# A gated transformer layer on one core: the first batch's y + gate * broadcast is summed by VectorE and turned once by TensorE

### Which function is being tuned?

```python
y = layernorm(x)                                   # per token
thought = layer_norm(y)[:, -1, :] @ agg_w + agg_b  # one row per batch
for _ in range(4):
    t = layer_norm(thought)
    thought = thought + gelu(t @ d1_w + d1_b) @ d2_w + d2_b
broadcast = (thought @ bc_w + bc_b)[:, None, :]
gate = sigmoid(y @ gate_w + gate_b)
out = y + gate * broadcast
return x + tanh(g_ffn) * layer_norm(out)           # per token, over the 512 features
```

### What does the change do?

For batch 0, VectorE no longer builds DIAG. It computes GT * BT + YT in place in GT, chunk by chunk (`mix`), and TensorE transposes the sum once; `fin_y` of batch 0 is gone. The other batches are computed as before. The code also has a GpSimd form of the sum (`MIX_POOL`), which is empty here. The waits that stood in `fin_y` move to `fin_bank`, which counts the uses of the banks.

```diff
 PE_ORDER
-    gate.3.3.2.0 gate.3.3.3.0 deep.4.0 deep.4.1 gate.3.3.0.1 fold.4.0 fold.4.1 gate.3.3.1.1 deep.5.0 deep.5.1
-    fin_y.0.0 fold.5.0 fold.5.1 gate.3.3.2.1 fin_y.0.1 gate.3.3.3.1 fin_g.0.0 fin_y.0.2 fin_g.0.1 fin_g.0.2 fin_y.0.3
-    fin_g.0.3 fin_y.1.0 fin_g.1.0 fin_y.1.1 fin_g.1.1 ...
+    gate.3.3.2.0 gate.3.3.3.0 deep.4.0 deep.4.1 gate.3.3.0.1 fold.4.0 fold.4.1 gate.3.3.1.1 deep.5.0 deep.5.1 fold.5.0
+    fold.5.1 gate.3.3.2.1 gate.3.3.3.1 fin_g.0.0 fin_g.0.1 fin_g.0.2 fin_g.0.3 fin_y.1.0 fin_g.1.0 fin_y.1.1 fin_g.1.1
...
 DVE_ORDER
-    shift.3 t1.3 th.4 sigmoid.2 bt diag.0 sigmoid.3 diag.1 osums.0 centre_o.0.0 ostats.0 centre_o.0.1 centre_o.0.2
+    shift.3 t1.3 th.4 sigmoid.2 bt mix.0.0 mix.0.1 mix.0.2 mix.0.3 sigmoid.3 diag.1 osums.0 centre_o.0.0 ostats.0
...
+            def mix(b, c):
+                dve.wait_ge(sigmoid_ready, b + 1)
+                dve.wait_ge(bt_ready, 1)
+                dve.scalar_tensor_tensor(out=GT[b][:, c], in0=GT[b][:, c], scalar=BT[:, c, b:b + 1], in1=YT[b][:, c],
+                                         op0=ALU.mult, op1=ALU.add).then_inc(mix_ready[b], 1)
...
+            def fin_bank(b, j):
+                n = fin_at[fin_key(b, j)]
+                if n == 1:
+                    pe.wait_ge(bt_ready, 1)
+                if n == 4:
+                    pe.wait_ge(read["gate"], C * B)
+                before = fin.before[fin_key(b, j)]
+                if before:
+                    pe.wait_ge(centred_ready, J * before[1] + before[2] + 1)
+                return ps[fin.bank[fin_key(b, j)]]
...
             def fin_g(b, j):
-                pe.wait_ge(sigmoid_ready, b + 1)
-                pe.wait_ge(diag_ready[b], 1)
-                for c in range(C):
-                    ins = pe.matmul(ps[fin.bank["fin_y", b, j]][:, c * P:(c + 1) * P], GT[b][:, c, j * P:(j + 1) * P],
-                                    DIAG[:, b, c], start=False, stop=True, skip_group_check=True)
+                if b in MIXED:
+                    pe.wait_ge(mix_ready[b], C)
+                    dst = fin_bank(b, j)
+                    for c in range(C):
+                        ins = pe.transpose(dst[:, c * P:(c + 1) * P], GT[b][:, c, j * P:(j + 1) * P], IDENT[:])
+                else:
+                    pe.wait_ge(sigmoid_ready, b + 1)
+                    pe.wait_ge(diag_ready[b], 1)
+                    for c in range(C):
+                        ins = pe.matmul(ps[fin.bank[fin_key(b, j)]][:, c * P:(c + 1) * P], GT[b][:, c, j * P:(j + 1) * P],
+                                        DIAG[:, b, c], start=False, stop=True, skip_group_check=True)
                 ins.then_inc(ready["fin_g"], 1)
```

More of the change, by code:

```diff
@@ L72 @@
     fold.3.0 fold.3.1 gate.3.2.3.1 sum.5 wide.3.0 sumsq.5 wide.3.1 turn_h.3.0 gate.3.3.0.0 turn_h.3.1 gate.3.3.1.0
-    gate.3.3.2.0 gate.3.3.3.0 deep.4.0 deep.4.1 gate.3.3.0.1 fold.4.0 fold.4.1 gate.3.3.1.1 deep.5.0 deep.5.1
-    fin_y.0.0 fold.5.0 fold.5.1 gate.3.3.2.1 fin_y.0.1 gate.3.3.3.1 fin_g.0.0 fin_y.0.2 fin_g.0.1 fin_g.0.2 fin_y.0.3
-    fin_g.0.3 fin_y.1.0 fin_g.1.0 fin_y.1.1 fin_g.1.1 fin_y.1.2 fin_y.1.3 fin_y.2.0 fin_g.1.2 fin_g.1.3 fin_g.2.0
-    fin_y.2.1 fin_g.2.1 fin_y.2.2 fin_y.2.3 fin_y.3.0 fin_g.2.2 fin_g.2.3 fin_g.3.0 fin_y.3.1 fin_g.3.1 fin_y.3.2
-    fin_g.3.2 fin_y.3.3 fin_g.3.3""")
+    gate.3.3.2.0 gate.3.3.3.0 deep.4.0 deep.4.1 gate.3.3.0.1 fold.4.0 fold.4.1 gate.3.3.1.1 deep.5.0 deep.5.1 fold.5.0
+    fold.5.1 gate.3.3.2.1 gate.3.3.3.1 fin_g.0.0 fin_g.0.1 fin_g.0.2 fin_g.0.3 fin_y.1.0 fin_g.1.0 fin_y.1.1 fin_g.1.1
+    fin_y.1.2 fin_y.1.3 fin_y.2.0 fin_g.1.2 fin_g.1.3 fin_g.2.0 fin_y.2.1 fin_g.2.1 fin_y.2.2 fin_y.2.3 fin_y.3.0
+    fin_g.2.2 fin_g.2.3 fin_g.3.0 fin_y.3.1 fin_g.3.1 fin_y.3.2 fin_g.3.2 fin_y.3.3 fin_g.3.3""")
 ACT_ORDER = steps_of("""
@@ L110 @@
     shift.1 t1.1 th.2 lhs.4 centre.4 squares.4 thb.2 var.4 shift.2 t1.2 th.3 lhs.5 centre.5 squares.5 var.5 thb.3
-    shift.3 t1.3 th.4 sigmoid.2 bt diag.0 sigmoid.3 diag.1 osums.0 centre_o.0.0 ostats.0 centre_o.0.1 centre_o.0.2
-    centre_o.0.3 out.0.3 osums.1 centre_o.1.0 centre_o.1.1 ostats.1 centre_o.1.2 centre_o.1.3 osums.2 out.1.3
-    centre_o.2.0 ostats.2 centre_o.2.1 centre_o.2.2 osums.3 centre_o.2.3 ostats.3 centre_o.3.0 centre_o.3.1
-    centre_o.3.2 out.2.3 out.3.0 centre_o.3.3 out.3.3""")
+    shift.3 t1.3 th.4 sigmoid.2 bt mix.0.0 mix.0.1 mix.0.2 mix.0.3 sigmoid.3 diag.1 osums.0 centre_o.0.0 ostats.0
+    centre_o.0.1 centre_o.0.2 centre_o.0.3 out.0.3 osums.1 centre_o.1.0 centre_o.1.1 ostats.1 centre_o.1.2
+    centre_o.1.3 osums.2 out.1.3 centre_o.2.0 ostats.2 centre_o.2.1 centre_o.2.2 osums.3 centre_o.2.3 ostats.3
+    centre_o.3.0 centre_o.3.1 centre_o.3.2 out.2.3 out.3.0 centre_o.3.3 out.3.3""")
 POOL_ORDER = steps_of("""
@@ L157, in flamingo_layer @@
     assert LAST == DOWN[0]
+    MIX_DVE, MIX_POOL = (0,), ()
+    MIXED = MIX_DVE + MIX_POOL
     x_d = x.rearrange("b (p j) d -> b p j d", j=J)
@@ L315, in flamingo_layer @@
         q16 = Banks(PE_ORDER, {"turn_w", "turn_x", "turn_d", "turn_a"}, (2, 3))
-        fin = Banks(PE_ORDER, {"fin_y"}, (2, 0, 1, 3, 4, 5, 6, 7))
+        fin = Banks([s for s in PE_ORDER if s[0] == "fin_y" or s[0] == "fin_g" and s[1] in MIXED], {"fin_y", "fin_g"},
+                    (2, 0, 1, 3, 4, 5, 6, 7))
+        fin_key = lambda b, j: ("fin_g" if b in MIXED else "fin_y", b, j)
+        fin_at = {key: n for n, key in enumerate(fin.bank)}
         nth, seen = {}, {}
@@ L363, in flamingo_layer @@
         diag_ready = [sem(f"diag_ready{b}") for b in range(B)]
+        mix_scaled = {b: sem(f"mix_scaled{b}") for b in MIX_POOL}
+        mix_ready = {b: sem(f"mix_ready{b}") for b in MIXED}
         x2_pool_ready, x2_dve_ready = sem("x2_pool_ready"), sem("x2_dve_ready")
@@ L541, in a_mul, with mix_a @@
                                    ALU.mult).then_inc(a_ready[h], 1)
+            def mix_a(b, c):
+                pool.wait_ge(mix_scaled[b], c + 1)
+                pool.tensor_tensor(GT[b][:, c], GT[b][:, c], YT[b][:, c], ALU.add).then_inc(mix_ready[b], 1)
             def out_(b, j):
@@ L548, in _ @@
             steps = dict(rstd=rstd, root=root, root2=root2, scale_w=scale_w, scale_x=scale_x, scale_d=scale_d,
-                         scale_a=scale_a, add_x=add_x, rstd1=rstd1, add_beta=add_beta, rsb=rsb, rstdo=rstdo, a_mul=a_mul, out=out_)
+                         scale_a=scale_a, add_x=add_x, rstd1=rstd1, add_beta=add_beta, rsb=rsb, rstdo=rstdo, a_mul=a_mul, mix_a=mix_a,
+                         out=out_)
             for kind, *at_ in POOL_ORDER:
@@ L579, in osum @@
                     act.wait_ge(ready["fin_g"], J * b + j + 1)
-                    sum_rows(sums_after["osum", b] - 4 + 2 * j, ps[fin.bank["fin_y", b, j]][:, :],
+                    sum_rows(sums_after["osum", b] - 4 + 2 * j, ps[fin.bank[fin_key(b, j)]][:, :],
                              NMEANO[:, b, j:j + 1], SSUMO[:, b, j:j + 1])
@@ L722, in diag, with mix_s @@
                 ins.then_inc(diag_ready[b], 1)
+            def mix_s(b, c):
+                act.wait_ge(sigmoid_ready, b + 1)
+                act.wait_ge(bt_ready, 1)
+                act.activation(GT[b][:, c], GT[b][:, c], ACT.Copy, scale=BT[:, c, b:b + 1]).then_inc(mix_scaled[b], 1)
             def rescale(b, j):
@@ L732, in _ @@
                          unturn_x=unturn_x, unturn_d=unturn_d, unturn_a=unturn_a, silu=silu, scale_rows=scale_rows, y_norm=y_norm,
-                         y_out=y_out, tanh=tanh, rows=rows, rows_h=rows_h, gelu=gelu, diag=diag, rescale=rescale)
+                         y_out=y_out, tanh=tanh, rows=rows, rows_h=rows_h, gelu=gelu, diag=diag, mix_s=mix_s, rescale=rescale)
             for kind, *at_ in ACT_ORDER:
@@ L1055, in diag @@
                                   BT[:, :, b:b + 1].to_broadcast([P, C, P]), ALU.mult).then_inc(diag_ready[b], 1)
+            def mix(b, c):
[3 more added lines that the diff above has]
+                                         op0=ALU.mult, op1=ALU.add).then_inc(mix_ready[b], 1)
             def ostats(b):
-                moments(range(2, J), lambda j: ps[fin.bank["fin_y", b, j]][:, :], STO[:, b], MVO[:, b], VEO[:, b], FFN_EPS,
+                moments(range(2, J), lambda j: ps[fin.bank[fin_key(b, j)]][:, :], STO[:, b], MVO[:, b], VEO[:, b], FFN_EPS,
                         varo_ready[1], lambda j: (ready["fin_g"], J * b + j + 1))
@@ L1072, in centre_o @@
                 mean, op = (NMEANO[:, b, j:j + 1], ALU.add) if j < 2 else (MVO[:, b, j, 0:1], ALU.subtract)
-                dve.scalar_tensor_tensor(out=CO[:, b, j], in0=ps[fin.bank["fin_y", b, j]][:, :], scalar=mean,
+                dve.scalar_tensor_tensor(out=CO[:, b, j], in0=ps[fin.bank[fin_key(b, j)]][:, :], scalar=mean,
                                          in1=GAM_ROW[:], op0=op, op1=ALU.mult).then_inc(centred_ready, 1)
@@ L1087, in _ @@
                          cols=cols, last=last, centre=centre, squares=squares, var=var, lhs=lhs, thb=thb, t1=t1, th=th, shift=shift,
```

(19 more changed lines are left out.)

### What did one profiled run look like?

One profiled execution on the slowest core, in us unless ns is written; L12 is line 12 of the kernel. 1 busy time (PEld: TensorE's weight loads), 2 busy tenths in 40 slices (PEclk: granted clock), 3 DMA queues, 4 the chain that ended last, 5 costly groups with the idle time before them and its releaser, 6 DMA issues.

```text
span 245.6 us, 4849 instructions
## 1 busy us (share of the span) xinstructions
PE 210.6 (86%) x1743; PEld 158.7 (65%) x1752; DVE 172.2 (70%) x402; ACT 148.0 (60%) x277; POOL 138.4 (56%) x135
## 2 busy tenths in 40 slices
PE   6759879796667699999999999999999999999900
PEld 2446545683545368787788788866676666899900
DVE  3789999999999999989886774321205030479892
ACT  2372999998897994599647825541111114598940
POOL 2119229739999767989779999110105010026993
PEclk9988999889999999999999999999999999999995
DMA  6899994023200200004940325000000000000198
GB/s 191 322 379 413 410 422 177 1 55 118 84 6 0 85 3 0 0 3 130 382 176 0 83 90 171 0 3 3 1 3 3 0 3 0 3 0 4 65 306 312
DMA packets 12454, 27.06 MB, mean 110 GB/s; under 512 B 992, under 2 KB 3088, under 8 KB 11536
## 3 DMA queue, kind: packets, MB, share of 16 engines
q1 hardware_dynamic: 11856, 26.24, 29.9%
q10 hardware_dynamic: 576, 0.53, 0.6%
HBM read 22.57 MB, written 4.19 MB: 109 GB/s over the span
## 4 chain that ended last, share of the span: by engine, by line
PE 48%; DVE 16%; ACT 15%; POOL 7%; issue 7%; DMA 3%; SPq 1%; POOLq 1%; DVEq 0%; ACTq 0%
PE bank L1226 15%; PE bank L1277 7%; PE bank L1250 6%; PE bank L1199 5%; DVE TOP L844 5%; PE bank L1117 5%; DVE MX L788 4%; POOL X L546 4%; DMA W<-in_fside_BxS2xS_dram 3%; PE bank L1150 3%; PE bank L1177 2%; PE bank L1287 2%; DVE XN L851 2%; ACT AQ L616 2%; ACT WQ L616 2%
## 5 line engine op out<-in xcount | busy, mean ns | idle before, releaser
L1226 PE MATMUL bank<-YT,GATE 128*128 128x256 f32 x256 | 62.8, 384 | 0.0
L1226 PEld LDWEIGHTS bank<-YT,GATE 128*128 128x128 f32 x256 | 45.8, 190 | 7.1 <-issue 2.2
L788 DVE TENSOR_REDUCE MX<-bank 128x4 f32<-128x512 f32 x48 | 31.3, 683 | 2.1 <-PE bank L1117 1.9
L468 POOL TENSOR_TENSOR RSB<-VAR,NHALF 128x4 f32<-128x4 f32 x5 | 5.1, 1012 | 40.7 <-DVE VAR L985 40.7
L486 POOL TENSOR_TENSOR W<-W,S_ROW 128x512 f32<-128x512 f32 x16 | 20.9, 1335 | 1.2 <-ACT S_ROW L594 1.2
L509 POOL TENSOR_TENSOR X<-X,Z 128x512 f32<-128x512 f32 x16 | 20.6, 1303 | 0.8 <-DVE Z L935 0.6
L525 POOL TENSOR_TENSOR X<-X,BET_ROW 128x512 f32<-128x512 f32 x16 | 20.9, 1333 | 0.0
L761 DVE BATCH_NORM_STATS2 ST<-X 128x6 f32<-128x512 f32 x26 | 16.4, 680 | 3.8 <-DMA X<-in_x_dram 3.1
L468 POOL TENSOR_TENSOR S<-RT,HALF 128x4 f32<-128x4 f32 (+1 forms) x8 | 6.8, 856 | 20.5 <-DVE RT L815 20.5
L1199 PE MATMUL bank<-WQT,XQT 128*128 128x512 bf16 x60 | 14.7, 379 | 2.7 <-ACT WQT L642 1.4
L702 ACT ACTIVATE GT<-bank,GBH 128x512 f32<-128x512 f32 x16 | 10.7, 681 | 10.5 <-PE bank L1226 10.5
(11 more groups left out here) (178 smaller groups left out, 501.3 us busy)
## 6 DMA issues: line engine op xcount, KB each, us to landing
D<-in_L_ffn_d_w_dram SPq DMA_DIRECT2D x2, 4096.0 KB, 19.3
out_dram<-X SPq DMA_DIRECT2D x16, 256.0 KB, 3.6
X<-in_x_dram SPq DMA_DIRECT2D x3, 1024.0 KB, 10.5
W<-in_fside_BxS2xS_dram SPq DMA_DIRECT2D x3, 1024.0 KB, 9.8
DW<-in_ctx_dram SPq DMA_DIRECT2D x4, 512.0 KB, 5.8
W<-in_fside_BxS2xS_dram SPq DMA_DIRECT2D x4, 256.0 KB, 7.2
GATE<-in_L_ffn_gate_w_dram SPq DMA_DIRECT2D x1, 1024.0 KB, 8.3
AGG<-in_L_ffn_agg_w_dram SPq DMA_DIRECT2D x1, 1024.0 KB, 5.3
```

The source lines that it names most:

```text
L468: pool.tensor_tensor(dst, src, exponent, ALU.pow).then_inc(done, 1)
L788: dve.tensor_reduce(dst, ps[acc.bank[(kind,) + at_]][:, :].rearrange("p (c q) -> p c q", q=P), AX.X, ALU.max, apply_absolute_value=True).t ...
L1226: ins = pe.matmul(ps[acc.bank["gate", b, m]][:, half], GATE[:, c, m * P:(m + 1) * P], YT[b][:, c, half], start=(c == 0), stop=(c == C - 1) ...
```

### What were the times without the change?

| | |
|---|---|
| median of 3 runs | 247.33 us |
| profiled execution, own time | 247.4 us |
| span of its trace | 245.6 us |
| TensorE matmul busy | 210.6 us (86%) |
| VectorE busy | 172.2 us (70%) |
| ScalarE busy | 148.0 us (60%) |
| GpSimd busy | 138.4 us (56%) |

### Did it help?

Slower: a run takes 0.69% more time than it did.

The changed kernel takes 248.84 us (median of 4 runs, 248.68 to 248.98) against 247.14 us (median of 4, 246.83 to 247.44): ratio 1.0069, 95% interval 1.0051 to 1.0086. It is 1.7 us slower; 248.5 us, in a range from 247.7 to 249.1, had been forecast. The profiled execution took 248.98 us, with a span of 247.2 us.

What follows compares the result with a forecast made beforehand. The tail was taken as bound by the handoff from TensorE through ScalarE, VectorE and GpSimd to the stores. First row sum 2.3 - 0.5 - 0.25 = 1.5 us later, less 0.1 to 0.4 in pauses: +1.2, 248.5 us, range 247.7 to 249.1.

Steps and rivals of the forecast that it cites:

- VectorE hands over 2.2 to 2.4 us later: After BT, four multiply-adds of 2.8 to 3.1 us replace batch 0's 0.69 us DIAG, delaying VectorE's handoff by 2.2 to 2.4 us.
- The shorter work for TensorE gives 0.5 us back: On TensorE, a batch 0 tile needs four transposes in place of eight passes of 1.05 us, giving back about 0.5 us.
- The last fold (the matmuls that feed BT) is no longer held up by a transpose, 0.25 us: Before BT, transposes no longer stand ahead of the last fold, whose weight loads waited roughly 0.25 us for them.
- Batch 1 starts at nearly its old time, held by its own DIAG: TensorE's batch 1 starts nearly as before since VectorE's DIAG for it is late too; TensorE's remaining saving is off the path.
- GpSimd and the stores pass the delay on, less 0.1 to 0.4 us: From ScalarE's sums through GpSimd to the 16 stores, the delay arrives almost whole, 0.1 to 0.4 us lost in small pauses.
- The forecast of 1.2 us: At the kernel's end, the predicted total slowdown: +1.2 us, for 248.5 us.
- The strongest way to the other side: In the tail, TensorE runs ahead and VectorE's idle stretches soak up the delay: 247.0 us; chances faster 0.08, same 0.12.

### Why it came out slower, as forecast, and which step failed

**The main cause.** The change puts VectorE's four fused multiply-adds, 2.74 us, between the broadcast BT and TensorE's first work on batch 0 that needs it, in the place of one operation of 0.69 us (DIAG, a diagonal matrix of the broadcast). TensorE starts that work 3.07 us after BT's start, before it was 1.20 us, and the 1.87 us go to the end nearly one for one. Two runs show it. With three such operations, whose result nobody reads, put ahead of the old DIAG, TensorE started 1.83 us later and the kernel before took 248.80 us in place of 247.04. With only two of the four multiply-adds left, so that half of batch 0's features lack y and the broadcast, the changed kernel took 246.71 us, less than the 247.04 us of before. That the first of these runs took as long as the changed kernel (248.84 us) is chance: there the delay came alone, while the changed kernel also saved some work on TensorE and lost about as much by a slower clock.

**VectorE hands over 2.2 to 2.4 us later: the size was off.** It was 2.12 us, as four operations took 2.74 us, under the 2.8 to 3.1 us of the sum. The two that served as the measure (1.53 us) ran near the end, beside the stores and GpSimd's adds; why they took longer no run shows. And TensorE's start was only 1.87 us later, because DIAG, ready at 212.95 us, had not been what TensorE waited for before: the chain of waits goes through TensorE's own gate matmuls and y transposes. So the first 0.25 us of VectorE's delay cost nothing here, and 0.15 us in the kernel with the three extra operations.

**The shorter work for TensorE gives 0.5 us back: this step failed.** A tile of batch 0 needs four transposes in place of eight passes, but from TensorE's start to ScalarE's first row sum it was 1.15 us after and 1.10 us before. TensorE sat idle for 2.14 us waiting for VectorE. In that wait the granted clock fell from 1.00 to 0.50, from 2.4 to 1.2 GHz, at 213.7 us, and it was back only at 220.5 us, after 5.9 us of work. So 16 transposes took 3.67 us and the first eight gated passes 1.83 us, against 1.06 us. With nine idle matmuls put into the wait, the clock held, the 16 took 1.97 us, the first row sum came 0.70 us after TensorE's start, and the kernel took 248.04 us in place of 248.84. So 0.4 of the 0.5 us that had been forecast was there; the clock took it, and some 0.4 us more further on. The Trainium skill's page "TensorE: Matmul & The Clock Gate", in "What's actually happening", says that the default state is the throttled one and that activity releases it; the trace agrees, with 0.50 after the idle wait and 1.00 after the work that followed it.

**The last fold (the matmuls that feed BT) is no longer held up by a transpose, 0.25 us: right in kind, slightly less in size.** From the start of the matmuls ahead of it to BT's own start it was 2.49 us before, and again in the kernel with the three extra operations, and 2.30 us in the changed kernel: 0.19 us.

**Batch 1 starts at nearly its old time, held by its own DIAG: not borne out.** Its y transposes began 6.54 us after BT's start, before it was 5.65 us, so 0.9 us later, and its DIAG was ready 1.8 us before they began; it was the half clock that held TensorE. Their lines, before and after:

```profile
217.70 0.60 PE L1301 MATMUL bank<-IDENT,YT 128*128 128x128 f32 x4
```

```profile
218.04 1.06 PE L1330 MATMUL bank<-IDENT,YT 128*128 128x128 f32 x4
```

With nine idle matmuls in the wait and the clock unbroken they began 4.87 us after BT's start, earlier than before, and DIAG did not hold them there either. This mattered to ScalarE's row sums of batch 1, but not much: from the first row sum to GpSimd's first add was 8.82 us in the changed kernel, 8.66 before and 8.55 with the nine matmuls.

**GpSimd and the stores pass the delay on, less 0.1 to 0.4 us: right in the mechanism, but the loss of delay did not come.** From GpSimd's first add to the first store was 8.38 us before and 8.37 us after, and from there to the end 14.21 and 14.29 us. GpSimd's pauses behind it were as long as before, 0.28 and 0.22 us; they soaked up nothing.

**The sum.** 1.87 us for the start, 0.05 for the first tile, 0.16 up to GpSimd's first add, 0.07 behind it, less 0.19 for the fold: 1.96 us in the traces. The times give 1.7 us, with an interval of 1.3 to 2.1; 0.8 us of it is the clock's, by the run with the nine idle matmuls. The forecast of 1.2 us had a start too late by 0.4, a gain of 0.5 that did not come, and a loss of delay in pauses of 0.3 that did not either. The errors partly cancelled, so the nearness of the number is in part luck.

The strongest way to the other side, TensorE running ahead and the idle stretches taking up the delay, did not occur even with the clock unbroken: that kernel was still 1.0 us slower than the one before.

Left open: why TensorE's clock fell in a wait of 2.14 us, 1.3 us into it, and not in one of 1.67 us; each was traced once. Not tried: every transpose waits for all four multiply-adds, though a chunk's transpose needs only that chunk's; whether a wait chunk by chunk would win back part of the 1.87 us no run shows.

### What carries over to other kernels?

When work moves from one engine to another behind the last value of a serial chain, cost it from that value to the first result that the next engine can use: here 2.74 us on VectorE in the place of 0.69 us put TensorE's start 1.87 us later, for a saving of 0.4 us on TensorE. Ask what the engine that is relieved does meanwhile: if it stands idle, its clock may fall, and the saving with it. A short run with filler matmuls in the wait, and one with the delay alone added to the old kernel, separate the two prices.

### What did the runs show of the hardware?

- TensorE's granted clock fell from 1.00 to 0.50 about 1.3 us into an idle wait of 2.14 us (idle from 212.43, half clock from 213.7), and half speed outlasted the wait by 5.9 us of unbroken transposes and gated matmuls. Idle waits of 1.67 us (the kernel before with three extra operations on VectorE) and 0.82 us (two multiply-adds in place of four) left it at 1.00.
- 128x128 float32 transposes came every 0.23 us at half clock (16 in 3.67 us) and every 0.12 us at full clock (16 in 1.97 us).
- VectorE's fused multiply-add of 128x512 float32, all in SBUF, took 0.75 us alone (the adds of x at 222.18 and 228.24 us in the kernel before) and 0.69 us each in a row (four in 2.74 us); near the end, beside the stores, two took 1.53 us.
